# Inverse roots as powers on GpSimd, one sum of squares per tile, and a new order of work

## The edit

GpSimd gets every inverse root: a guard (add or max) and then a power of -0.5, two linked instructions. ScalarE's logarithms and exponentials for roots and VectorE's Newton steps go. The squares of q and k of a tile stand in one buffer and are summed by one reduction of 1,024 columns, with one root for its 16 sums. GpSimd multiplies the keys by the sine table. Building the tables and the scale and shift ahead of the feed-forward part move to VectorE (the first from GpSimd, the second from ScalarE); the factor 8 of the queries moves into their scale. The tables' load moves from ScalarE's queue into SyncE's, behind the first weights. All four engines' orders of beats are new; those of TensorE, VectorE and ScalarE are left out here.

```diff
-        w.bqs w.load_w2 b.cm.0 b.cm.1 a.cm.0 a.cm.1
+        a.rsx b.rsx a.rs.0.1 a.rs.0.0 a.sin.0.1.1 a.sin.0.0.1 b.rs.0.0 w.bqs b.rs.0.1 b.sin.0.0.1 b.sin.0.1.1 b.fw_rs a.lnr.0.0 a.lnr.0.1 b.lnr.0.1 b.lnr.0.0
+        a.rs.1.0 a.sin.1.0.1 a.rs.1.1 a.sin.1.1.1 b.rs.1.0 b.sin.1.0.1 b.rs.1.1 b.sin.1.1.1 a.lnr.1.0 a.lnr.1.1 w.load_w2 b.lnr.1.0 b.lnr.1.1 a.rsy.1 a.rsy.0
+        b.rsy.0 b.rsy.1 b.cm.0 b.cm.1 a.cm.1 a.cm.0
     """,
 }
...
+            load("tables", tables[:], w["tables"])
...
+            nc.gpsimd.memset(minus_half[:], -0.5)
...
-            for l in range(DEPTH):
-                nc.gpsimd.tensor_tensor(tab_cos[:, l].rearrange("p t a n -> p t (a n)"), rot_cos,
-                                        qk_scale[:, l].unsqueeze(1).to_broadcast([P, TILES, 2 * DIM_HEAD]), ALU.mult)
-                for h in range(2):
-                    here, there = slice(32 * h, 32 * h + 32), slice(32 * (1 - h), 32 * (2 - h))
-                    last = nc.gpsimd.tensor_tensor(tab_sin[:, l, :, :, here], rot_sin[:, :, :, here],
-                                                   qk_scale_halves[:, l, :, there].unsqueeze(1).to_broadcast([P, TILES, 2, 32]), ALU.mult)
-                last.then_inc(tab_ready, 1)
-                if l == 0:
-                    nc.gpsimd.tensor_copy(bandb[:].rearrange("p t n -> p (t n)"), table["band"]).then_inc(band_ready, 1)
+            nc.gpsimd.tensor_copy(bandb[:].rearrange("p t n -> p (t n)"), table["band"]).then_inc(band_ready, 1)
...
+            def root(out, x, guard, op):
+
+                link(nc.gpsimd.tensor_scalar(out, x, guard, None, op))
+                return nc.gpsimd.tensor_tensor(out, out, minus_half[:, 0:out.shape[-1]], ALU.pow)
...
+                if name == "rsx":
+                    pool.wait_ge(*after("DVE", s, "momx"))
+                    js = slice(TILES * s, TILES * (s + 1))
+                    root(rstd[:, js], meanvar[:, js, 1], 1e-5, ALU.add).then_inc(*done("Pool", s))
+                if name == "lnr":
+                    pool.wait_ge(*after("DVE", s, "lnm", a, t))
+                    root(rstd[:, j:j + 1], meanvar[:, j, 1:2], 1e-5, ALU.add).then_inc(*done("Pool", s))
+                if name == "rsy":
+                    j = TILES * s + a
+                    pool.wait_ge(*after("DVE", s, "momy", a))
+                    root(rstd[:, j:j + 1], meanvar[:, j, 1:2], 1e-5, ALU.add).then_inc(*done("Pool", s))
+                if name == "fw_rs":
+                    pool.wait_ge(*after("DVE", B_, "fw_norm"))
+                    root(fw_r[:, 0:NT], ms0[:], 1e-6, ALU.add)
+                    root(fw_r[:, NT:], hs0[:].rearrange("p t h -> p (t h)"), 1e-24, ALU.max).then_inc(*done("Pool", s))
+                if name == "rs":
+                    pool.wait_ge(*after("DVE", s, "red", a, t))
+                    root(ssq[:, j], qk_n[:, j], 1e-24, ALU.max).then_inc(*done("Pool", s))
+                if name == "sin":
+                    pool.wait_ge(*after("DVE", W, "tab", a))
+                    pool.wait_ge(*after("DVE", s, "unit", a, t))
+                    tab = tab_sin[:, a, t, 1].rearrange("p (a n) -> p a n", a=2).unsqueeze(1).to_broadcast([P, HEADS, 2, DIM_HEAD // 2])
+                    halves = bufB[:, j, heads_of(1)].rearrange("p h (a n) -> p h a n", a=2)
+                    nc.gpsimd.tensor_tensor(bufA[:, j, heads_of(1)].rearrange("p h (a n) -> p h a n", a=2), halves[:, :, ::-1], tab, ALU.mult
+                                            ).then_inc(*done("Pool", s))
...
-            act.dma_start(tables[:], w["tables"]).then_inc(loaded["tables"], 16)
...
-            def rsqrt(s, out, x, **log):
-
-                nonlocal n_link
-                n_link += 1
-                bias = log.pop("exp_bias")
-                nc.scalar.activation(out, x, ACT.Ln, **log).then_inc(act_link, 1)
-                act.wait_ge(act_link, n_link)
-                nc.scalar.activation(out, out, ACT.Exp, scale=-0.5, bias=bias).then_inc(*done("Activation", s))
-
...
-                if name == "rs":
-                    use(LN_EXP)
-                    act.wait_ge(*after("DVE", s, "red", a, t, k))
-                    n = heads_of(k)
-                    rsqrt(s, ssq[:, j, n], qk_n[:, j, n], scale=LN_SCALE, exp_bias=ln_root[:] if k else ln_root8[:])
...
-                            scale=q_factor[:, j, 2 * i + h:2 * i + h + 1],
+                            scale=ssq[:, j, 2 * i + h:2 * i + h + 1],
...
-                if name == "hn":
-                    act.wait_ge(loaded["small"], 16)
-                    act.wait_ge(*after("PE", s, "hn", a, t))
-                    nc.scalar.activation(hnT[:, s, tok(t)], bank[:, 2 * t + 1, P:2 * P], ACT.Identity, bias=ln_b[:, a:a + 1],
-                                         scale=ln_g[:, a:a + 1]).then_inc(*ready)
...
-            def newton(y, x, t, plus=0.0, factor=1.0, out=None):
-
-                link(nc.vector.scalar_tensor_tensor(t, y, -0.5 / factor ** 2, y, ALU.mult, ALU.mult))
-                if plus:
-                    link(nc.vector.scalar_tensor_tensor(t, x, plus, t, ALU.add, ALU.mult))
-                else:
-                    link(vt(t, t, x, ALU.mult))
-                return nc.vector.scalar_tensor_tensor(y if out is None else out, t, 1.5, y, ALU.add, ALU.mult)
...
-                link(newton(rstd[:, r], meanvar[:, r, 1], newt[:, r, 0], plus=1e-5))
...
                 if name == "red":
-                    dve.wait_ge(*after("Activation", s, "sq", a, t, k))
-                    n = heads_of(k)
-                    link(nc.vector.tensor_reduce(qk_sum[:, j, n, 0], squares(j, k), AX_X, ALU.add))
-                    nc.vector.tensor_reduce(qk_n[:, j, n], qk_sum[:, j, n], AX_X, ALU.max).then_inc(*ready)
-                if name == "qfac":
-                    dve.wait_ge(*after("Activation", s, "rs", a, t, 0))
-                    dve.wait_ge(*after("DVE", s, "red", a, t, 0))
-                    n = heads_of(0)
-                    newton(ssq[:, j, n], qk_n[:, j, n], newt[:, j, n], factor=8.0, out=q_factor[:, j]).then_inc(*ready)
+                    dve.wait_ge(*after_all("Activation", s, ("sq", a, t, 0), ("sq", a, t, 1)))
+                    nc.vector.tensor_reduce(qk_n[:, j], bufA[:, j], AX_X, ALU.add).then_inc(*ready)
                 if name == "unit":
-                    n = heads_of(1)
-                    dve.wait_ge(*after("Activation", s, "rs", a, t, 1))
-                    dve.wait_ge(*after("DVE", s, "red", a, t, 1))
-                    link(newton(ssq[:, j, n], qk_n[:, j, n], newt[:, j, n]))
-                    vt(bufB[:, j, n], bank[:, 2 * t + 1, :].rearrange("p (h n) -> p h n", n=DIM_HEAD),
-                       ssq[:, j, n].unsqueeze(2).to_broadcast([P, HEADS, DIM_HEAD]), ALU.mult).then_inc(*ready)
-                if name in ("cos", "sin"):
-                    dve.wait_ge(tab_ready, a + 1)
+                    dve.wait_ge(*after("Pool", s, "rs", a, t))
+                    vt(bufB[:, j, heads_of(1)], bank[:, 2 * t + 1, :].rearrange("p (h n) -> p h n", n=DIM_HEAD),
+                       ssq[:, j, heads_of(1)].unsqueeze(2).to_broadcast([P, HEADS, DIM_HEAD]), ALU.mult).then_inc(*ready)
+                if name == "cos":
+                    dve.wait_ge(*after("DVE", W, "tab", a))
                     if k == 0:
                         dve.wait_ge(*after("Activation", s, "sq", a, t, 0))
-                        raw_qk = bank[:, 2 * t, :].rearrange("p (h n) -> p h n", n=DIM_HEAD)
+                        source = bank[:, 2 * t, :].rearrange("p (h n) -> p h n", n=DIM_HEAD)
                     else:
                         dve.wait_ge(*after("DVE", s, "unit", a, t))
-                        raw_qk = bufB[:, j, heads_of(1)]
-                    if name == "cos":
-                        vt(bufC[:, j, heads_of(k)], raw_qk, tab_cos[:, a, t, k].unsqueeze(1).to_broadcast([P, HEADS, DIM_HEAD]), ALU.mult
-                           ).then_inc(*ready)
-                    else:
-                        tab = tab_sin[:, a, t, k].rearrange("p (a n) -> p a n", a=2).unsqueeze(1).to_broadcast([P, HEADS, 2, DIM_HEAD // 2])
-                        halves = raw_qk.rearrange("p h (a n) -> p h a n", a=2)
-                        vt(bufA[:, j, heads_of(k)].rearrange("p h (a n) -> p h a n", a=2), halves[:, :, ::-1], tab, ALU.mult
-                           ).then_inc(*ready)
+                        source = bufB[:, j, heads_of(1)]
+                    vt(bufC[:, j, heads_of(k)], source, tab_cos[:, a, t, k].unsqueeze(1).to_broadcast([P, HEADS, DIM_HEAD]), ALU.mult
+                       ).then_inc(*ready)
+                if name == "sin":
+                    dve.wait_ge(*after("DVE", W, "tab", a))
+                    dve.wait_ge(*after("Activation", s, "sq", a, t, 0))
+                    dve.wait_ge(*after("DVE", s, "red", a, t))
+                    tab = tab_sin[:, a, t, 0].rearrange("p (a n) -> p a n", a=2).unsqueeze(1).to_broadcast([P, HEADS, 2, DIM_HEAD // 2])
```

(119 more changed lines are left out.)

96 lines of the change are left out of this document (9 added, 87 removed).

## The computation

```python
def l2norm(t):
    return t / jnp.clip(jnp.linalg.norm(t, axis=-1, keepdims=True), 1e-12)
...
q = l2norm(q) * qs
k = l2norm(k) * ksc
# rotary_xpos
q = q * cos * scale + rotate_half(q) * sin * scale
k = k * cos / scale + rotate_half(k) * sin / scale
o = local_attention(q, k, v)          # softmax of q*8 @ k inside windows of 64
...
h = (h - mu) / jnp.sqrt(var + 1e-05) * lg + lb
h = h @ w1 + b1
a, g = jnp.split(h, 2, axis=-1)
x = x + (a * jax.nn.gelu(g, approximate=False)) @ w2 + b2
```

## Baseline

| what | before |
|---|---|
| time, median of 3 runs | 203.12 us (202.96 to 204.66) |
| the profiled execution: time, span of its slowest core | 203.32 us, 201.5 us |
| spans of the 8 cores | 199.0 to 201.5 us |
| granted TensorE clock, mean over the core | 0.983 of full speed |

### Profiler output for the unedited kernel

How to read it: one execution, slowest core, us unless ns; L and a number is a source line. 1 busy time by engine, 2 the same in 40 slices (tenths; PEclk the granted TensorE clock), 3 DMA queues, 4 the chain that set the end, 5 groups by cost and what they waited for, 6 DMA issues and landing times.

```text
span 201.5 us, 4655 instructions; the slowest of 8 cores (199.0 to 201.5 us)
## 1 busy us (share of the span) xinstructions
PE 183.2 (91%) x1592; PEld 153.4 (76%) x1592; DVE 165.1 (82%) x591; ACT 133.3 (66%) x365; POOL 7.6 (4%) x21
## 2 busy tenths in 40 slices
PE   3988977998999999979999995979999999999994
PEld 3744743796898476648778984868989999999993
DVE  2399999999789999999898797577899999997213
ACT  3162969988786597589698855557644555677550
POOL 0250000000000000000000010000040000000000
PEclk9999999999999999999999997599999999999999
DMA  5999996100000002011000038000000000000001
GB/s 81 293 308 338 299 354 225 35 0 3 2 3 0 0 0 56 0 30 30 3 0 0 3 117 301 0 3 0 0 5 2 0 3 2 0 3 0 0 3 52
DMA packets 5253, 12.86 MB, mean 64 GB/s; under 512 B 445, under 2 KB 3311, under 8 KB 4847
## 3 DMA queue, kind: packets, MB, share of 16 engines
q1 hardware_dynamic: 4655, 7.79, 13.2%
q0 software_dynamic: 288, 4.19, 6.1%
q10 hardware_dynamic: 288, 0.59, 1.1%
HBM read 11.24 MB, written 0.26 MB: 57 GB/s over the span
## 4 chain that ended last, share of the span: by engine, by line
PE 55%; DVE 30%; issue 6%; DMA 4%; ACT 2%; DVEq 0%; SPq 0%; ACTq 0%
PE ps L923 45%; PE ps L926 6%; PE ps L930 5%; DMA x<-x 4%; DVE ssq L760 4%; DVE bufC L622 3%; DVE qk_sum L724 3%; DVE bufA L622 2%; DVE ge L789 2%; DVE h2T L622 2%; DVE m_w_lo L622 1%; DVE stats L653 1%; DVE tables L622 1%; DVE xT L799 1%; DVE bufB L622 1%
## 5 line engine op out<-in xcount | busy, mean ns | idle before, releaser
L581 ACT ACTIVATE qkT<-ps,small 128x256 f32<-128x256 f32 x64 | 25.5, 478 | 14.2 <-PE ps L923 14.1
L923 PE MATMUL ps<-m_w,qkT 128*128 128x128 f32 x256 | 30.9, 275 | 0.0
L923 PEld LDWEIGHTS ps<-m_w,qkT 128*128 128x128 f32 x256 | 29.8, 192 | 0.0
L923 PE MATMUL ps<-wqkv,hT 128*128 128x512 f32 x48 | 24.7, 607 | 2.5 <-DVE bufC L622 1.7
L523 ACT ACTIVATE bufB<-ps,ssq,q_factor 128x128 f32<-128x128 f32 x64 | 23.7, 470 | 1.0 <-DVE ssq L761 0.8
L923 PE MATMUL ps<-x_hi,m_w_hi 128*128 128x256 f32 x64 | 19.9, 312 | 0.0
L923 PE MATMUL ps<-x_lo,m_w_hi 128*128 128x256 f32 x64 | 18.0, 282 | 0.0
L923 PE MATMUL ps<-x_hi,m_w_lo 128*128 128x256 f32 x64 | 18.0, 281 | 0.0
L926 PE MATMUL ps<-ident,bufB 128*128 128x128 f32 x104 | 16.0, 279 | 1.5 <-ACT bufB L523 1.3
L923 PE MATMUL ps<-hnT,w 128*128 128x128 f32 (+1 forms) x96 | 15.4, 308 | 1.2 <-ACT hnT L542 1.2
L923 PEld LDWEIGHTS ps<-hnT,w 128*128 128x128 f32 (+1 forms) x96 | 13.5, 205 | 2.6 <-issue 2.3
(11 more groups left out here) (178 smaller groups left out, 406.1 us busy)
## 6 DMA issues: line engine op xcount, KB each, us to landing
m_w_hi<-in_m_w POOLq DMA_DIRECT2D x1, 2048.0 KB, 14.6
m_w<-in_m_w SPq DMA_DIRECT2D x1, 2048.0 KB, 19.5
m_w<-in_m_w POOLq DMA_DIRECT2D x1, 2048.0 KB, 10.1
vmix<-v SPq DMA_DIRECT2D x8, 130.0 KB, 3.1
wqkv<-in_wqkv SPq DMA_DIRECT2D x3, 256.0 KB, 8.2
wqkv<-in_wqkv SPq DMA_DIRECT2D x1, 768.0 KB, 15.4
w<-in_w SPq DMA_DIRECT2D x1, 682.0 KB, 15.1
tables<-in_tables ACTq DMA_DIRECT2D x1, 512.0 KB, 7.4
```

The costliest lines, as they stand in the source:

```text
L581: last = nc.scalar.activation(hbuf[:, s, a % 2, 2 * t + i, :], bank[:, 1 - t, S * i:S * (i + 1)], ACT.Relu, bias=m_b1[:, a, 2 * t + i:2 * ...
L923: return nc.tensor.matmul(out, a, b, start=start, stop=stop, skip_group_check=shared)
```

## Expected

TensorE was taken to set the end, with VectorE leading the chain earlier. Gains of 4, 2, 2 and perhaps 1 us, less 1 to 2 us given back, made -7.5 us: 195.5 us, range 190 to 202.

## Measured

The kernel now needs 2.8% more time.

The change made the kernel slower: the ratio of after to before is 1.0279, 95% interval 1.0211 to 1.0347. It took 209.16 us (208.7 to 209.3) beside 203.04 us before, about 6 us more. (Three of the six executions of after, and one of the early start further down, had cores with a granted clock of 0.81 to 0.85 and took 219.5 us or more; they are left out.) The profiled execution took 209.31 us; its slowest core has a span of 207.4 us.

What follows compares the result with a forecast made beforehand.

Steps and rivals of the forecast that it cites:

- TensorE sets the end: Whole kernel: TensorE, busy 183.2 of 201.5 us, sets the end; before about 145 us the waits run largely through VectorE.
- VectorE loses 19 us net: VectorE over the whole kernel: Newton steps, maxima and sine products leave, scale-and-shifts and table building arrive, some 19 us less net.
- ScalarE loses its roots: ScalarE over the whole kernel: roots go, about 15 us, with the scale-and-shift and four of eight later table loads, 5 us.
- GpSimd's sine product takes 1.35 us: Keys' sine product on GpSimd: 512 columns take about 1.35 us, twice VectorE's time, but beside other work.
- x lands sooner, worth 1 us: Kernel start: the input x arrives sooner, a gain of perhaps 1 us.
- Root latency in the norms gains 2 us: Norms: shorter latency of the roots, a gain of 2 us in the chain.
- The first attention gains 4 us and the second 2 us: VectorE work saved in the chain: about 4 us in the first attention (10 to 45 us), 2 us in the second (68 to 80 us).
- The rival: GpSimd's roots: if the two linked steps take over 3 us, late keys stall TensorE, giving 207 us; chance of slower 0.10.
- The sum of -7.5 us: Whole kernel: the gains in the attentions, norms and x, less 1 to 2 us given back at TensorE's limit, sum to -7.5 us.

## Afterwards

### Why the prediction was wrong

The prediction was 195.5 us (190 to 202) and faster with a chance of 0.80; the kernel took about 209 us. The main cause of the measured outcome is the power on GpSimd. A power of 16 columns took 2.93 us, each of eight tiles has one between its squares and its scaled keys, and VectorE waited 12.5 us for them. With a product of the same shape in place of the nine wide powers (so other root values), and nothing else changed, the kernel took 194.9 us; with each wide power taken twice, and right values, 236.2 us, beside 209.2 us with the change as it was. A second cause is GpSimd's late first root: with it taken ahead of GpSimd's waiting and loading, and VectorE's table building put later, the kernel took 203.9 us, 5.3 us less. With both edits it took 190.1 us. So an early start alone nearly undoes the loss of 6 us, and the cheap root alone takes the kernel 8 us below before; by size the power is the main cause, 14.2 us against 5.3.

Step by step:

- TensorE sets the end, and ahead of the experts the chain runs through VectorE's work, so work taken from VectorE is worth time. This held. With a product in place of the wide powers and an early first root, TensorE is busy for 94% of the span, its share of the chain of waits is 76%, and the kernel took 190.1 us against 203.2 us before.
- VectorE loses 19 us net. It lost 14.6 us (165.1 to 150.5). The added pieces were priced well: eight scale-and-shifts at 0.406 us, tables about 2.4 us, eight wide reductions at 1.21 us. Some 3 us were given back as VectorE's instructions grew longer: the keys' cosine product went from 0.685 to 0.851 us and the small scaling of the row maximum from 0.163 to 0.266 us. The last section shows why. Some 1.6 us more are not traced to a line.
- ScalarE loses its roots (15 us), a scale-and-shift and four table loads (5 us). It lost 19.9 us in all, and the loads behind the first went from 8 to 4 as counted.
- GpSimd's sine product takes 1.35 us. It took 1.27 us.
- x lands sooner, worth 1 us. This step failed. The first x landed no sooner (the second did, by 1.4 us, as the run with the early start read it at 8.4 in place of 9.8 us), and the first was normalised at 12.8 us in place of 5.7 us, because the root of its variance had gone to GpSimd, whose program first waits for the tables (10.4 us), casts the band and issues a 2 MB load. The new code showed that order. With those three put behind the roots of x and VectorE's table building behind the second x, the first x was normalised at 5.5 us and the time fell by 5.3 us, to about that of before.
- Root latency in the norms gains 2 us. By their pieces the narrow roots came out so: guard and power of one column took 0.23 + 0.57 us, where logarithm, exponential and three Newton steps had taken 0.29 + 0.20 + 0.47 us, some 2 us over twelve roots. What of it reached the end was not tried apart.
- The first attention gains 4 us and the second 2 us. These are the terms that failed most. They counted the work that left VectorE and put at nothing the root of each tile's 16 sums on GpSimd, for which VectorE now had to wait before it could scale the keys, though nothing in the trace of before priced a power. Guard and power took 0.36 + 2.93 us; before, ScalarE's two steps took 0.21 + 0.30 us and VectorE's three Newton steps 0.17 us each. The first add behind the first attention came at 60.0 us in place of 49.5, and the nine wide powers cost 14.2 us at the end.
- The rival: over 3 us for the two linked steps, 207 us. The two steps took 3.3 us for the wide roots (0.8 us for the narrow ones) and the time was 209 us. So the rival's condition and its result were both nearly met, while its chance of 0.10 was far too small for a term that no row priced and that stands in the path of eight tiles.
- The sum of -7.5 us. That the run with the product came to 194.9 us, close to 195.5 us, is partly chance: it still carries the late start. The rest of the change was worth more than forecast, 13.1 us with both mended, and at other places: the first add came 3.0 us earlier than before, but layer 0 ended at the same 78.1 us, and layer 1 took 46.3 us in place of 56.7. A part of that is TensorE's clock, of which the forecast had no term: before, its mean was 0.81 of full speed from 125 to 140 us, and with both mended 1.00 throughout (an estimate: at most 0.19 of 15 us, some 3 us). How much is the clock, how much the new orders and how much the lighter VectorE and ScalarE was not tried apart. Nor was a kernel run that has right root values and takes the wide roots on another engine.
